# Windows of 768 rows for 1024 in a segment sum, and a row norm moved from VectorE to ScalarE

**Trace summary.** One profiled execution on the slowest core, in us unless ns is written; L12 is line 12 of the kernel. 1 busy time (PEld: TensorE's weight loads), 2 busy tenths in 40 slices (PEclk: granted clock), 3 DMA queues, 4 the chain that ended last, 5 costly groups with the idle time before them and its releaser, 6 DMA issues. The chain is left out here.

```text
span 6018.2 us, 56574 instructions
## 1 busy us (share of the span) xinstructions
PE 3716.1 (62%) x15558; PEld 2683.1 (45%) x15558; DVE 3373.2 (56%) x6257; ACT 777.6 (13%) x1759; POOL 3730.1 (62%) x3884
## 2 busy tenths in 40 slices
PE   0006666369200049989987776767666666646995
PEld 0002222136200049978864444444444444326884
DVE  8999999864500048884336556555333333276213
ACT  8500000123100000013230000000000000022331
POOL 1777777777877778401127777777777777601552
PEclk9999999999655579999998778787777777667997
DMA  4333333333233369940023333333334333721225
GB/s 105 98 98 104 105 100 104 102 103 105 88 104 100 105 214 333 310 151 1 1 78 104 104 104 103 104 104 105 106 106 106 106 106 106 86 69 54 73 72 167
DMA packets 577688, 661.27 MB, mean 110 GB/s; under 512 B 214095, under 2 KB 447625, under 8 KB 577187
## 3 DMA queue, kind: packets, MB, share of 16 engines
q0 software_dynamic: 145440, 364.03, 21.2%
q1 hardware_dynamic: 366046, 286.87, 16.5%
q10 hardware_dynamic: 65956, 7.55, 0.9%
HBM read 518.73 MB, written 139.39 MB: 109 GB/s over the span
## 5 line engine op out<-in xcount | busy, mean ns | idle before, releaser
L1651 POOL DMA_INDIRECT rows<-projected_rows,pw_in x1664 | 1598.9, 961 | 577.6 <-issue 478.7
L623 POOL DMA_INDIRECT rows_by_src<-ring,pos_src x1563 | 1550.1, 992 | 453.7 <-issue 432.3
L1900 PE MATMUL pg<-rows,hot 128*125 128x256 f32 x3328 | 1174.3, 490 | 649.1 <-DVE hot L1740 354.7
L1900 PEld LDWEIGHTS pg<-rows,hot 128*125 128x125 f32 x3328 | 723.3, 236 | 1073.2 <-DVE hot L1740 504.2
L1666 DVE TENSOR_TENSOR agg<-agg,pg 125x256 f32 x832 | 349.4, 420 | 1066.7 <-PE pg L1900 1062.6
L1156 PE MATMUL pw<-hot,win 128*128 128x125 f32 x3968 | 451.9, 276 | 640.0 <-DVE hot L1100 637.4
L1156 PEld LDWEIGHTS pw<-hot,win 128*128 128x128 f32 x3968 | 447.1, 192 | 645.0 <-DVE hot L1100 637.9
L1100 DVE SCALAR_TENSOR_TENSOR hot<-win,win_base,iota_f 128x1000 f32<-128x1000 f32 x248 | 339.2, 1368 | 575.1 <-DMA win<-rows_by_src 565.6
L918 PE MATMUL pqkv<-hots 128*126 128x450 bf16 x1042 | 458.5, 595 | 205.7 <-DVE hots L652 205.7
L1740 DVE SCALAR_TENSOR_TENSOR hot<-pw_in,m_block_first,g_numbers 128x250 f32<-128x250 int32 x832 | 391.5, 471 | 39.6 <-DMA m_wn<-in_L_gnn_W_r 14.3
L918 PEld LDWEIGHTS pqkv<-hots 128*126 128x126 bf16 x1042 | 193.3, 216 | 471.7 <-DVE hots L652 395.5
(11 more groups left out here) (431 smaller groups left out, 5500.7 us busy)
## 6 DMA issues: line engine op xcount, KB each, us to landing
win<-rows_by_src SPq DMA_DIRECT2D x248, 516.0 KB, 5.1
ring<-in_edge_attr SPq DMA_DIRECT2D x142, 704.0 KB, 5.2
rows<-projected_rows,pw_in POOLq DMA_INDIRECT x1664, 2.8
rows_by_src<-ring,pos_src POOLq DMA_INDIRECT x1563
XT<-moe_results SPq DMA_DIRECT2D x25, 448.0 KB
e_w<-in_L_ffn_W SPq DMA_DIRECT2D x16, 512.0 KB
pw_in<-pairs_by_dst SPq DMA_DIRECT2D x432, 2.0 KB
pw_in<-pairs_by_dst ACTq DMA_DIRECT2D x400, 2.0 KB
```

Source lines behind the costliest of these rows:

```text
L623: pool.indirect_dma_start(rows_d, bass.IndirectOffsetOnAxis(ap=pos_src[:, c:c + 1].bitcast(U32), axis=0), ring4[:, n % RINGS, c - n * HC, ...
L1651: pool.indirect_dma_start(rows[:, (2 * (s % RU) + r) * D:(2 * (s % RU) + r + 1) * D], None, proj_d, bass.IndirectOffsetOnAxis(ap=pairs_of( ...
L1900: mm = pe.matmul(pg[0:P, s % 4, 0:D], hot[:, ((s % 4) * 2 + r) * P:((s % 4) * 2 + r + 1) * P], rows[:, (2 * (s % RU) + r) * D:(2 * (s % RU ...
```

**Starting point.**

| what | before |
|---|---|
| time, median of 3 runs | 6011.4 us |
| profiled execution, its own time | 6020.15 us |
| its span in the trace | 6018.2 us |
| GpSimd's scatters of the edge rows (L623, 1563 of them) | first starts at 130.1 us, last at 2166.2 us |
| norm loop of attention on VectorE (L744, 50 tiles) | first starts at 1133.6 us, last at 1261.1 us |
| window loop of the sum, TensorE's matmuls (L1156) | first starts at 2183.2 us, last at 2637.5 us |
| busy over the whole span: PE, DVE, ACT, POOL | 62%, 56%, 13%, 62% |

**Task.**

```python
# N = 6250 nodes, D = 256, E = 200000 edges, edge_attr (E, 128)
xn = layernorm(x)                                   # (6250, 256)
edge_proj = edge_attr @ W_sum + b_sum
sum3d = segment_sum(edge_proj, src, num_segments=6250)
cent_term = sigmoid(centralities @ W_cent + b_cent)
vor_term = sigmoid(voronoi_values @ W_vor + b_vor)
gnn = xn + z_in[in_deg] + z_out[out_deg] + cent_term + vor_term + sum3d
x = x + gnn + mix(xn)                               # mix: linear attention, 8 heads
...
```

**Patch.** W1 goes from 1024 to 768, so a window has 6 row slots for 8, its one-hot 750 numbers a partition for 1000, its load 387 KB for 516 KB, and NW1 is 312 for 248. As 768 is no power of two, the number of windows of a tile is rounded in another way. In the norm loop, ScalarE makes xn as rstd * R + shift with shift = -mean * rstd; VectorE no longer makes xn, and two instructions of three operands, with rstd + 1 as a factor, take the place of three additions to R.

```diff
--- before.py
+++ after.py
@@ -31,7 +31,7 @@
 TS = 256
 PAD_KEY = 99999
 HI, LOW, ABREAST = 42, 150, 3
-W1 = 1024
+W1 = 768
 R1 = W1 // 128
 W2 = 256
 NW1 = -(-((E + NT * (W1 - 1)) // W1) // 8) * 8
@@ -196,7 +196,6 @@
     def sort_dve(dve, ch, tools, hi, width, tab_b, tab_s, first2, signs, base=None):
 
         mask, cnt, tot, first, col, col_i, cum, row, win_f, ps, counted, summed = tools
-        shift = width.bit_length() - 1
         nw = tab_b.shape[1]
         block_counted = sem("block_counted")
 
@@ -226,9 +225,8 @@
         ch.step(dve.tensor_scalar(first2[:], first[:], -1.0, None, ALU.add))
 
         ch.step(dve.tensor_copy(col[0:NT, 0:1], ps[0:NT, 0, 128:129]))
-        ch.step(dve.tensor_scalar(col_i[0:NT, 0:1], col[0:NT, 0:1], float(width - 1), None, ALU.add))
-        ch.step(dve.tensor_scalar(col_i[0:NT, 1:2], col_i[0:NT, 0:1], shift, None, ALU.arith_shift_right))
-        ch.step(dve.tensor_copy(col[0:NT, 1:2], col_i[0:NT, 1:2]))
+        ch.step(dve.tensor_scalar(col[0:NT, 1:2], col[0:NT, 0:1], (width - 1) / 2, 1.0 / width, ALU.add, ALU.mult))
+        ch.step(dve.tensor_scalar(col[0:NT, 1:2], col[0:NT, 1:2], MAGIC, -MAGIC, ALU.add, ALU.add))
         ch.step(dve.scalar_tensor_tensor(out=col[0:NT, 2:3], in0=col[0:NT, 1:2], scalar=-float(width),
                                          in1=col[0:NT, 0:1], op0=ALU.mult, op1=ALU.add))
         dve.sem_inc(counted)
@@ -483,6 +481,7 @@
         xn = hots[0:P, 0:4 * D].bitcast(F32)
         cv = hots[0:P, 4 * D:12 * D].bitcast(F32)
         deg_out = sbuf(ctx, "deg_out", [P, NT])
+        grown, shift, norm_ready = sbuf(ctx, "a_grown", [P, NT]), sbuf(ctx, "a_shift", [P, NT]), sem("norm_ready")
         kmax_t = sbuf(ctx, "kmax_t", [128, NT * 2])
         kmax = sbuf(ctx, "kmax", [128, 2])
         neg_kmax = sbuf(ctx, "neg_kmax", [128, D])
@@ -730,27 +729,29 @@
             layer_stats(dve, ch, Rt)
             dve.wait_ge(weights_in, 128)
 
+            ch.step(dve.tensor_tensor(shift[:], mean[:], rstd[:], ALU.mult))
+            ch.step(dve.tensor_scalar(shift[:], shift[:], -1.0, None, ALU.mult))
+            dve.tensor_scalar(grown[:], rstd[:], 1.0, None, ALU.add).then_inc(norm_ready, 1)
+            dve.wait_ge(norm_ready, 1)
+
             def add_terms(t, u):
 
-                at(dve, sg_ready, t + 1, passed["dve"])
-                for k in range(2):
-                    ch.step(dve.tensor_tensor(Rt(t), Rt(t), cv[:, (2 * u + k) * D:(2 * u + k + 1) * D], ALU.add))
-
-            def norm(t, u, i):
+                c = cv[:, u * 2 * D:(u + 1) * 2 * D]
+                dve.wait_ge(sg_ready, t + 1)
+                dve.wait_ge(xn_ready, t + 1)
+                ch.step(dve.scalar_tensor_tensor(out=Rt(t), in0=Rt(t), scalar=grown[:, t:t + 1], in1=c[:, 0:D], op0=ALU.mult, op1=ALU.add))
+                ch.step(dve.scalar_tensor_tensor(out=Rt(t), in0=c[:, D:2 * D], scalar=shift[:, t:t + 1], in1=Rt(t), op0=ALU.add, op1=ALU.add))
+
+            def terms(t, u, i):
                 if later(t):
-                    at(dve, xt_ready, t - 1, passed["dve"])
                     add_terms(t - 2, u)
-                x_u = xn[:, u * D:(u + 1) * D]
-                dve.tensor_scalar(x_u, Rt(t), mean[:, bass.ds(t, 1)], rstd[:, bass.ds(t, 1)], ALU.subtract, ALU.mult).then_inc(xn_ready, 1)
-                at(dve, xn_ready, t + 1, passed["dve"])
-                ch.step(dve.tensor_tensor(Rt(t), Rt(t), x_u, ALU.add))
                 for k in range(2):
                     ins = dve.scalar_tensor_tensor(out=cv[:, (2 * u + k) * D:(2 * u + k + 1) * D], in0=wcv[:, 2 * k * D:(2 * k + 1) * D],
                                                    scalar=nvec[:, bass.ds(t + k * NT, 1)], in1=wcv[:, (2 * k + 1) * D:(2 * k + 2) * D],
                                                    op0=ALU.mult, op1=ALU.add)
                 ins.then_inc(cv_ready, 1)
 
-            each_tile(norm)
+            each_tile(terms)
             add_terms(NT - 2, 0)
             add_terms(NT - 1, 1)
 
@@ -868,13 +869,23 @@
                               counts_d[which, :, 0:N].rearrange("v (t p) -> t v p", p=P)).then_inc(counts_in, 16)
             finish_stats_act(act)
 
-            def store_xt(t, u, i):
-                at(act, cv_ready, t + 1, passed["act"])
+            act.wait_ge(norm_ready, 1)
+
+            def store_xt(t):
+                act.wait_ge(xt_ready, t + 1)
+                act.copy(XT[:, t * TS:t * TS + 2 * P], ptr[:, t % 2, 0:2 * P]).then_inc(xt_stored, 1)
+
+            def norm(t, u, i):
+                if t >= 2:
+                    act.wait_ge(xt_ready, t - 1)
+                act.activation(xn[:, u * D:(u + 1) * D], Rt(t), ACT.Identity, bias=shift[:, t:t + 1], scale=rstd[:, t:t + 1]).then_inc(xn_ready, 1)
+                act.wait_ge(cv_ready, t + 1)
                 act.activation(cv[:, u * 2 * D:(u + 1) * 2 * D], cv[:, u * 2 * D:(u + 1) * 2 * D], ACT.Sigmoid).then_inc(sg_ready, 1)
-                at(act, xt_ready, t + 1, passed["act"])
-                act.copy(XT[:, bass.ds(t * TS, 2 * P)], ptr[:, u, 0:2 * P]).then_inc(xt_stored, 1)
-
-            each_tile(store_xt)
+                if t:
+                    store_xt(t - 1)
+
+            each_tile(norm)
+            store_xt(NT - 1)
             act.wait_ge(v_ones, 2)
 
             def store_qt(t, u):
```

**Outcome.** The edit hardly moved the run time (+0.5%).

The changed kernel takes 6042.23 us, the median of 8 runs (6040.05 to 6044.43), against 6013.04 us for the kernel before, run beside it (8 runs). The ratio is 1.005, with a 95% interval of 1.0039 to 1.006: it is slower by 29 us (23 to 36). The profiled execution took 6039.74 us, its span is 6037.9 us.

The account below looks back on a forecast made before the run. The prediction took TensorE to bound the window loop and GpSimd's scatters to end attention. It summed 25 us of matmuls saved, less 7, plus 2 to about 20 us faster: 5991 us, range 5979 to 6010.

Parts of the forecast that it names:

- 25 us less, if TensorE stays the limit: Window loop of layer one: 3744 matmuls for 3968, 224 x 0.114 = 25 us less, at 1.36 us a window.
- VectorE ... 1.33 to 1.37 us a window, a tie with TensorE: Window loop while GpSimd gathers: VectorE's 1.63 us busy a window, less 0.26 to 0.3, comes level with TensorE.
- Any fixed cost of a piece fills the rest: Window loop's DMA, 0.95 and 0.87 busy: a third more pieces; 5 to 8 us off the gain while GpSimd gathers.
- The one-hot's new time: VectorE in the window loop: a one-hot of 750 elements takes about 1.0 us, 0.26 less than one of 1000.
- The strongest way to slower: Window loop: DMA transfer costs 1.58 us at either width, 493 us for 451, kernel 6053; any slowdown over 0.2%: chance 0.09.
- Attention: 0 to 3 us: Attention block: about 40 us less VectorE work, but GpSimd's edge-row scatters end the block, so 0 to 3 us gained.

**Why the prediction was wrong.**

The forecast was 20 us faster (5991 us); the kernel got 29 us slower. The main cause, shown: at the head of each turn of 8 windows VectorE reads eight numbers into registers, which takes 1.85 us with either width and holds back the turn's second one-hot. With windows of 1.79 us on TensorE this cost 0.26 us a turn; with windows of 1.34 us TensorE runs dry and waits 1.35 us (1.75 while GpSimd gathers), in 38 turns for 30. With these reads spread over the windows and nothing else altered, the changed kernel took 5996.4 us for 6020.8 us of the kernel before: the loss was gone. That it was then 24 us faster, near the forecast's 20, is in part luck, since the same spreading with windows of 1024 rows took 8 us off by itself (6012.9 for 6020.8 us); about 17 us are left for the change.

Point by point:

- **"25 us less, if TensorE stays the limit."** The term was right, and the condition failed. TensorE has 224 matmuls less, 25 us of work. (The 0.113 to 0.114 us a matmul of the forecast already held the gap of before, spread over 128 matmuls; without it one takes 0.1117 us.) But the loop minus its matmuls at 0.1117 us each is 454.3 - 443.2 = 11 us before and 478.7 - 418.2 = 60.5 us after: gaps took 49 us more, and 49 - 25 is the 24 us by which the loop grew. With the reads spread the loop took 431.4 us, against 445.0 us for windows of 1024 rows with the reads spread as well.
- **"VectorE ... 1.33 to 1.37 us a window, a tie with TensorE."** This is the step that failed. It costed VectorE by its busy time, averaged over windows, and so put the read at nothing: a read into registers is not counted as busy. An average with the read in it would not have given the loss either. VectorE needs 1.11 us for a window in which it waits for nothing and about 1.9 us more at the head of a turn, which is an estimate from the trace of 8 x 1.11 + 1.9 = 10.8 us a turn beside TensorE's 10.72; the turn took 12.07. VectorE adds a product two windows behind its one-hot and so can't work ahead of TensorE. What counts is one chain: from the last addition before the read to TensorE's start on the turn's second one-hot, 4.78 us, 2.40 of them over the read. It has to fit into what TensorE has in hand at that moment, three windows less the 0.59 us by which the addition comes late. That fell from 4.77 to 3.43 us, while the chain only fell from 5.04 to 4.78 us; the difference of the two is the 1.35 us. The mark was in the trace of before: an idle time of 1.14 us before the addition, once a turn, put down to "issue". It cost 0.26 us there, so it looked harmless.
- **"Any fixed cost of a piece fills the rest", 5 to 8 us off for the stretch with GpSimd's gathers.** A loss of that size was there, but by VectorE and not by the DMA engines. With the reads spread, a turn took 11.06 us while GpSimd gathered, 3% over its 10.72 us of matmuls and about 7 us in 20 turns; with 1024 rows and the reads spread it took 14.29 us, as long as its matmuls. VectorE was busy 75.9 of 80 us there, so the tie that the forecast named held in that stretch once the read was out of the way. A fixed cost of a piece doesn't show: the DMA engines moved 331 and 292 GB/s at shares of 0.95 and 0.87, as with pieces a third larger (333 and 291 GB/s). The one-hot's new time was right, 0.999 us for about 1.0, where GpSimd is still.
- **The strongest way to slower, a transfer that costs the same for fewer rows (6053 us).** The time came near it, by another cause: the share of the DMA engines fell, and the same transfers were fast enough once the reads were spread.
- **Attention: 0 to 3 us.** Right as far as the noise lets it be seen. With the norm moved to ScalarE and windows of 1024 rows, the ratio was 1.0006 (0.9996 to 1.0016). VectorE's work there shrank by about 0.7 us a tile, 36 us for the forecast's 40, but in both kernels TensorE, VectorE and ScalarE are idle from 1660 us on, and the last scatters start at 2166 and 2164 us. With the windows alone changed, the kernel lost 25 us, the whole of it within the intervals.

That TensorE's gap is a race between a chain on VectorE and work in hand on TensorE, and not a price of a turn, is shown by windows of 896 rows: the sum over the chain, raised by the 0.1 us that it was short for the other two widths, gave a turn of 13.3 us beforehand, and 13.3 us was measured. With the eight numbers read at the same place by two reads, 0.5 us shorter together, the turn lost 0.4 us where GpSimd was still.

**What to carry to other kernels.**

When the work in a software-pipelined loop is cut into smaller pieces, list what is paid once a turn and doesn't shrink: register reads, the jump, a table. Compare each with the lead, in time, that the bottleneck engine has at that point (pieces in hand x time of one); the lead shrinks with the piece, the fixed part does not. An engine that has to follow the bottleneck at a fixed distance can't make up for such a pause beforehand, even where it is idle on average. Read small idle times marked "issue" once a turn as a warning, however little they cost so far, and spread such reads over the turn where each hides behind an instruction.

**What the runs showed of the hardware.**

The time of a read into registers went neither by the count of numbers nor by their place alone. On VectorE eight numbers that begin two before a multiple of eight took 1.85 us, eight that begin at one (a table in a later stage) 0.59 us, six 0.80 to 0.84, four 0.34, two 0.53 and one 0.30 us; SyncE took 0.53 us for eight. The long read is the same beside a one-hot of 1.00 and of 1.26 us, so it doesn't wait for it. Why it is long was not tested; that the two parts of it, read apart, took 0.5 us less is shown.

VectorE's one-hot of 750 numbers took 1.00 us where GpSimd was still, and from 0.98 to 1.59 us, 1.14 on average from 2260 to 2340 us, while GpSimd gathered and added rows.

The Trainium skill, "Runtime: NRT & Kernel Launch", section "Instruction fetch mechanics", puts such a load at about 200 ns a register, of loads from HBM. These reads are from SBUF; the read of eight, 0.23 us a number, happens to agree, and the 0.53 us of SyncE for eight and 0.34 us of VectorE for four do not.
